# Two-layer transformer block on 8 cores: the first feed-forward by token tiles, with the rounding constant taken off on the way out of PSUM; POOL's key and value splits in the second attention, the rotary tables in the first

## The chip, the cores and the metric

The kernel runs as one program on all 8 cores of one Trainium2 chip. Each core has its own TensorE (PE in the profile), VectorE (DVE), ScalarE (ACT), GpSimd (POOL) and SyncE (SP, which only issues transfers here). The batch is 4 sequences of 256 tokens; two cores share a sequence, and each of them computes both 128-token tiles of it up to the second attention's keys and queries, and its own 128 output tokens from there on. The metric is the device time in microseconds of the slowest core.

## What is computed, cut to what matters

```python
x = x + L0_xattn(layernorm(x), ctx)        # first attention, 32 heads of 8
x = x + L0_ffn(layernorm(x))               # first feed-forward: the part that changes
x = x + L1_xattn(layernorm(x), ctx)        # second attention, 256 context keys + 256 own
x = x + L1_ffn(layernorm(x))               # mixture with low-rank experts

def activation_quant(x):                   # one scale for each token
    scale = 127 / clip(max(abs(x), axis=-1), 1e-5)
    return clip(round(x * scale), -128, 127) / scale
def bitlinear(x, w): return activation_quant(x) @ weight_quant(w).T   # weights -1, 0, 1 times a mean
L0_ffn = bitlinear(silu(bitlinear(x, w1)) * bitlinear(x, w2), w3)     # 256 -> 704 -> 256
```

Everything outside the quantised layers is done to nearly float32 accuracy: a float32 operand is split in place into two bf16 halves (high and low), and three products stand for one. POOL makes most of those low halves (`split_in_place`, L826: word minus its high half).

## The kernel before, in words

The program is a row of blocks (`nc.Block()`), one for each layer, with a barrier of all engines between two blocks; inside a block each engine has its own hand-written order and waits on semaphores. PSUM is seen as four pairs of banks, `p.pair[0..3]`, 1,024 float32 wide each.

**First attention** (`first_attention`). SP issues the weight loads in the order WVC, WKC, w12, w3, WK, WV, WQ, the rotary tables `ropeK` and `ropeQ`, `qkw`, and later WO, WA, WG. POOL splits the weights in that order as they land. PE ends with the output projection (L676) and then with `context_value(p, pe, 1)` (L841, six matmuls), the second token tile of the second attention's context values; DVE ends with the residual sum (L505) and the layer norm's statistics (L507).

**First feed-forward** (`first_ffn`), both token tiles t = 0, 1. It is interleaved with preparations for the second attention: PE computes context keys (L854), the mean squares of the keys (`context_means`, L870), and the scales spread over a bank (`context_scales`, L891); DVE builds a diagonal (`diagonals`, L882 and L884) and scales the keys (`context_keys_out`, L897); POOL splits the values and the keys (`context_gpsimd`).
The layer's own chain is: DVE normalises (L109), takes the largest magnitude (L738), quantises (L744: multiply and add MAGIC = 1.5 * 2^23, which rounds) and takes MAGIC off again into bf16 (L746); PE transposes four bf16 blocks (L785); DVE copies them out of PSUM (L751); PE makes gate and up of tile 0, then of tile 1, into `G[t]` and `U[t]` (L796, one signal `s_a` for each tile); ACT takes Silu of the gate (L724); DVE multiplies by up (L757), and when both tiles are done it takes the maxima of both in one instruction (L759), three small steps (L760 to L762), quantises each tile (L764) and takes MAGIC off into bf16 (L767); PE transposes (L806), ACT copies to SBUF (L728), PE makes the down projection (L811), DVE adds it to X (L773) and takes statistics (L775).
PE is filled with matmuls on zeros (`keep_warm`, L85): four before the transposes, 13 after the scales.

**Second attention** (`second_attention`). PE opens with seven fillers, then transposes the normalised input (L1189). DVE multiplies the five rotary tables by the norms' weights (L1065), then goes on with the low half of the transposed input (L1067). POOL waits for the rotated keys (`s_kt`). The scores (L1246) wait for `ctx_ktlo`, the products with the values for `ctx_vlo`.

## Time and profile before

| | us |
|---|---|
| three runs | 208.14, 210.61, 211.41 (median 210.61) |
| the profiled execution | 209.9 |
| its slowest core, span | 208.1 |
| what lies around the span | 1.8 |
| spans of the eight cores | 203.4 to 208.1 |
| busy on the slowest core: PE, DVE, ACT, POOL | 185.0, 139.7, 95.9, 91.3 |

The profile is of one execution, and its page is that of core 7, the slowest. Times in the views are microseconds from the core's first instruction, the second number is how long the instruction or the merged run of instructions took. The granted clock is TensorE's: 1.0 is 2.4 GHz, 0.5 is 1.2 GHz. A row's end in square brackets tells how long the engine was idle before it and what released it. PE times are modelled at their ends, since matmuls overlap.

### The profile page before, as it was taken

To read this page: it belongs to the slowest core of one execution; us is meant where nothing else is said; L and a number is where in the kernel's file an instruction comes from. 1 tells how busy PE (TensorE), PEld (TensorE's weight loads), DVE (VectorE), ACT (ScalarE), POOL (GpSimd) and SP (SyncE) were. 2 spreads that over 40 slices of the span, in tenths; PEclk is the share of its full clock that TensorE was granted. 3 is DMA by queue.
4 is the path that set the end of the run, shared out by engine and by line. 5 is a ranking of instruction groups with operands and counts; after the bars stand their busy time and mean duration, and the time that the engine had idled before them with its cause. 6 is when DMAs were issued, how large, how long until landed. Compare 5 with 4: busy or idle time off the path is not lost.

```text
span 208.1 us, 3873 instructions; the slowest of 8 cores (203.4 to 208.1 us)
## 1 busy us (share of the span) xinstructions
PE 185.0 (89%) x1516; PEld 132.3 (64%) x1516; DVE 139.7 (67%) x316; ACT 95.9 (46%) x197; POOL 91.3 (44%) x105
## 2 busy tenths in 40 slices
PE   7269699999899889759899988999899999999994
PEld 2158367655456644329793456777776997888872
DVE  4349787875794757876995658758564772865673
ACT  2011479955635621513537556564537474322220
POOL 8996066759400400300068999999970000000000
PEclk9757999999999958999996999999999999999999
DMA  5999999992000000039999100000000000000000
GB/s 113 245 287 302 320 297 298 298 306 95 2 3 0 0 0 0 3 83 260 298 304 335 61 3 0 3 0 0 3 2 0 3 3 0 0 3 2 3 0 25
DMA packets 11608, 20.61 MB, mean 99 GB/s; under 512 B 1732, under 2 KB 7494, under 8 KB 11334
## 3 DMA queue, kind: packets, MB, share of 16 engines
q1 hardware_dynamic: 10374, 19.48, 30.6%
q10 hardware_dynamic: 928, 0.79, 1.5%
q0 software_dynamic: 288, 0.10, 0.5%
q8 instruction: 12, 0.20, 0.4%
q14 instruction: 6, 0.05, 0.1%
HBM read 20.33 MB, written 0.13 MB: 98 GB/s over the span
## 4 chain that ended last, share of the span: by engine, by line
PE 38%; DVE 9%; ACT 7%; issue 2%; DVEq 0%
PE d L1652 9%; PE d L1667 4%; PE c L1271 3%; PE c L1246 3%; ACT E L1016 3%; PE c L1303 3%; PE d L1601 2%; DVE ropeT L1117 2%; PE d L1587 1%; PE c L1258 1%; PE d L85 1%; ACT ropeT L1024 1%; PE d L1661 1%; PE c L1225 1%; PE c L1290 1%
## 5 line engine op out<-in xcount | busy, mean ns | idle before, releaser
L826 POOL TENSOR_TENSOR kv_room<-kv_room 128x512 bf16<-128x512 f32 x6 | 6.6, 1118 | 46.6 <-DVE kv_room L1093 17.0
L463 DVE TENSOR_REDUCE NM<-pair 128x2 bf16<-128x512 f32 (+1 forms) x24 | 15.8, 687 | 5.2 <-PE pair L578 3.1
L1652 PE MATMUL d<-zm,WB 128*128 128x256 bf16 x168 | 19.3, 273 | 0.0
L1652 PEld LDWEIGHTS d<-zm,WB 128*128 128x128 bf16 x168 | 16.3, 98 | 1.9
L1016 ACT ACTIVATE E<-c,bias,rq 128x512 f32<-128x512 f32 x16 | 12.3, 774 | 5.5 <-DVE bias L1108 5.5
L1246 PE MATMUL c<-kv_room,QT 128*128 128x512 bf16 x48 | 14.6, 423 | 0.1
L1117 DVE TENSOR_TENSOR ropeT<-c,ropeT 128x512 bf16<-128x512 f32 x16 | 10.7, 684 | 5.6 <-ACT ropeT L1024 5.6
L826 POOL TENSOR_TENSOR WB<-WB 128x448 bf16<-128x448 f32 x16 | 14.3, 937 | 0.0
L1024 ACT ACTIVATE ropeT<-c 128x512 bf16<-128x512 f32 x16 | 9.2, 598 | 9.4 <-PE c L1258 9.4
L79 ACT ACT_TABLE_LOAD x8 | 10.3, 1283 | 3.5 <-issue 3.4
L1103 DVE TENSOR_REDUCE nm<-c 128x1 f32<-128x512 f32 x16 | 10.6, 681 | 1.5 <-PE c L1247 1.5
L1271 PE MATMUL c<-kv_room,ropeT 128*128 128x128 bf16 x144 | 10.1, 218 | 1.2 <-DVE ropeT L1117 1.2
L1271 PEld LDWEIGHTS c<-kv_room,ropeT 128*128 128x128 bf16 x144 | 8.9, 96 | 2.8 <-DVE ropeT L1117 1.8
L85 PE MATMUL pair<-warm 128*128 128x512 bf16 x31 | 9.1, 441 | 1.3 <-POOL warm L294 1.3
L1667 PE MATMUL d<-WQ,WDA 128*128 128x256 bf16 x84 | 10.3, 273 | 0.0
L1258 PE MATMUL c<-identf,E 128*128 128x128 f32 x64 | 9.1, 273 | 0.0
L388 ACT ACTIVATE kv_room<-pair 128x512 f32<-128x512 f32 x15 | 8.0, 618 | 2.5 <-PE pair L602 2.5
L1667 PEld LDWEIGHTS d<-WQ,WDA 128*128 128x128 bf16 x84 | 8.1, 98 | 1.2 <-DVE WQ L1544 0.2
L826 POOL TENSOR_TENSOR WO<-WO 128x4096 bf16<-128x4096 f32 x1 | 7.0, 7017 | 3.8 <-DMA WO<-WO_in 3.8
L826 POOL TENSOR_TENSOR WQ<-WQ 128x4096 bf16<-128x4096 f32 x1 | 7.0, 7017 | 3.5 <-DMA WQ<-WQ_in 3.5
L476 DVE CAST Qt<-pair 2x512 bf16<-2x512 f32 x8 | 5.6, 697 | 3.9 <-PE pair L592 3.8
L1246 PEld LDWEIGHTS c<-kv_room,QT 128*128 128x128 bf16 x48 | 4.9, 106 | 4.8 <-issue 1.3
(310 smaller groups left out, 477.3 us busy)
## 6 DMA issues: line engine op xcount, KB each, us to landing
WB<-WB_in SPq DMA_DIRECT2D x1, 3584.0 KB, 17.6
WQ<-WQ_in SPq DMA_DIRECT2D x1, 2048.0 KB, 16.2
WO<-WO_in SPq DMA_DIRECT2D x1, 2048.0 KB, 21.7
WG<-WG_in SPq DMA_DIRECT2D x1, 1792.0 KB, 16.5
WDA<-WDA_in SPq DMA_DIRECT2D x1, 1792.0 KB, 25.0
raw<-w12T_in SPq DMA_DIRECT2D x1, 1408.0 KB, 15.9
WA<-WA_in SPq DMA_DIRECT2D x1, 1024.0 KB, 23.8
WD<-WD_in SPq DMA_DIRECT2D x1, 896.0 KB, 20.4
```

The source lines that it names most:

```text
L85: pe.matmul(out, p.warm[:, 0:P], p.warm[:, :], start=True, stop=True)
L463: v.tensor_reduce(out, src, AX.X, ALU.max, negate=True).then_inc(s_fa, 1)
L826: return g.tensor_tensor(half(words, 1), words_f32(words), half(words, 0), ALU.subtract)
L1016: act.activation(E[:, u % 2, h, :], Sb(h)[:, :], ACT.Exp, bias=bias[:, u % 2, h:h + 1], scale=rq[:, 1, REP1 * u + h:REP1 * u + h + 1], acc ...
L1024: act.activation(PTs[:, i % 4, 0, :], turned(u, k)[:, :], ACT.Copy).then_inc(s_phi, 1)
L1103: ch.add(v.tensor_reduce(nm[:, u % 2, h:h + 1], Sb(h)[:, :], AX.X, ALU.max, negate=True))
L1117: v.tensor_tensor(PTs[:, i % 4, 1, :], turned(u, k)[:, :], PTs[:, i % 4, 0, :], ALU.subtract).then_inc(s_plo, 1)
L1246: pe.matmul(Sb(h)[:, :], half(QT[:, REP1 * u + h, :, :], x), half(p.KT[:, u, :, :], y), start=(i == 0), stop=False)
L1258: mm = pe.transpose(turned(u, k)[:, h * P:(h + 1) * P], E[:, u % 2, h, k * P:(k + 1) * P], p.identf[:, :])
L1271: mm = pe.matmul(bank[6][:, h * P:(h + 1) * P], PTs[:, i % 4, x, h * P:(h + 1) * P], half(p.V[:, k, u * HD1:(u + 1) * HD1, :], y), start=( ...
L1652: mm = pe.matmul(lora(m, w), half(p.WB[:, w, t, m * P:(m + 1) * P, :], x), zm[:, y, w, t, :], start=(i == 0), stop=(i == 3 * ET1 - 1))
L1667: mm = pe.matmul(ranks(t), half(p.WDA[:, m, t * P:(t + 1) * P, :], x), HW[:, y, m, :], start=(m == 0 and i == 0), stop=(m == MT1 - 1 and i ...
```

## The change

In the feed-forward each token tile now goes its own way. Gate and up have separate signals (`s_g`, `s_u`), so that Silu of a tile starts after its gate. The maximum, the three small steps and the quantisation are done for a tile as soon as its product is there. MAGIC stays on the quantised values: they are transposed as float32, and taken off on the way out of PSUM, by DVE for the input (`hqT`, one instruction for each tile) and, for the hidden values, by ACT for four of the six blocks (Identity with bias `less` = -MAGIC) and by DVE for the other two. The two steps L746 and L767 and the copy L751 are gone. The down projection goes to `G[t]` instead of `U[t]`, as the transposes now fill `U[t]`. The two `context_keys_out` stand between the two tiles' last steps. The fillers after the scales are 8 and, behind tile 0's transposes, 4; six more stand at the block's end.
`context_value(p, pe, 1)` moves from the end of the first attention to the head of PE's order here. POOL has only one small memset in this block: its two value splits and two key splits (`context_gpsimd`) go to the head of the second attention's POOL order, behind `s_xn`. The five table products go from DVE in the second attention to POOL in the first, between the splits of WQ and WO.

```diff
-                split_weights(p, g, "WVC WKC WK WV WQ WO WA")
+                split_weights(p, g, "WVC WKC WK WV WQ")
+                g.wait_ge(p.loaded["rope"], 32)
+                g.wait_ge(p.loaded["qkw"], 16)
+                for table, w in ((p.ropeK[:, 0, :], 1), (p.ropeK[:, 1, :], 1), (p.ropeQ[:, 0, :], 0), (p.ropeQ[:, 1, :], 0), (p.ropeQ[:, 2, :], 2)):
+                    g.tensor_scalar(table, table, p.qkw[:, w:w + 1], None, ALU.mult).then_inc(p.tables, 1)
+                split_weights(p, g, "WO WA")
...
-                context_value(p, pe, 1)
...
+        turned = [U[1][:, 512 * t:512 * t + KD * P] for t in range(TB)]
+        front = 4
...
-                context_gpsimd(p, g)
+                g.memset(less[:, :], -MAGIC).then_inc(s_less, 1)
...
-                    act.wait_ge(s_a, t + 1)
+                    act.wait_ge(s_g, t + 1)
                     act.activation(sil[:, t, :], G[t][:, 0:HID0], ACT.Silu, scale=sa[:, 0, t:t + 1]).then_inc(s_sil, 1)
...
                 for t in range(TB):
                     act.wait_ge(s_ht, t + 1)
-                    src = G[t][:, 0:HT0 * 64].bitcast(BF16).rearrange("p (k n) -> p k n", n=P)
-                    act.activation(h2T[:, t, :, :], src, ACT.Copy).then_inc(s_h2T, 1)
+                    act.activation(h2T[:, t, 0:front, :], U[t][:, 0:front * P].rearrange("p (k n) -> p k n", n=P), ACT.Identity, bias=less[:, 0:1]).then_inc(s_front, 1)
...
                 for t in range(TB):
-                    ch.add(v.tensor_scalar(q[:, t, :], p.xn[:, t, :], qs[:, 0, t:t + 1], MAGIC, ALU.mult, ALU.add))
-                ch.wait()
-                v.tensor_scalar(hq[:, :, :], q[:, :, :], MAGIC + 127.0, MAGIC, ALU.min, ALU.subtract).then_inc(s_hq, 1)
+                    v.tensor_scalar(q[:, t, :], p.xn[:, t, :], qs[:, 0, t:t + 1], MAGIC, ALU.mult, ALU.add).then_inc(s_q, 1)
                 ch.link(v.tensor_scalar(qs[:, 1, :], am[:, :], 1.0 / 127.0, None, ALU.mult))
                 for i in range(2):
                     v.tensor_scalar(sa[:, i, :], qs[:, 1, :], p.mean[:, i:i + 1], None, ALU.mult).then_inc(s_sa, 1)
-                v.wait_ge(s_tr, 1)
-                v.tensor_copy(hqT[:, :, :], turned.rearrange("p (k n) -> p k n", k=KD)).then_inc(s_hqT, 1)
+                for t in range(TB):
+                    v.wait_ge(s_tr, t + 1)
+                    v.tensor_scalar(hqT[:, :, t * P:(t + 1) * P], turned[t].rearrange("p (k n) -> p k n", k=KD), MAGIC + 127.0, MAGIC, ALU.min, ALU.subtract).then_inc(s_hqT, 1)
...
                 for t in range(TB):
+                    peak, inv, up, down = (hm[:, i, t:t + 1] for i in range(4))
                     v.wait_ge(s_sil, t + 1)
-                    ch.add(v.scalar_tensor_tensor(h[:, t, :], U[t][:, 0:HID0], sa[:, 1, t:t + 1], sil[:, t, :], ALU.mult, ALU.mult))
-                ch.wait()
-                ch.link(v.tensor_reduce(hm[:, 0, :], h[:, :, :], AX.X, ALU.max, apply_absolute_value=True))
-                ch.link(v.tensor_scalar(hm[:, 0, :], hm[:, 0, :], 1e-5, None, ALU.max))
-                ch.link(v.reciprocal(hm[:, 1, :], hm[:, 0, :]))
-                ch.link(v.tensor_scalar(hm[:, 2, :], hm[:, 1, :], 127.0, None, ALU.mult))
+                    v.wait_ge(s_u, t + 1)
+                    ch.link(v.scalar_tensor_tensor(h[:, t, :], U[t][:, 0:HID0], sa[:, 1, t:t + 1], sil[:, t, :], ALU.mult, ALU.mult))
+                    ch.link(v.tensor_reduce(peak, h[:, t, :], AX.X, ALU.max, apply_absolute_value=True))
+                    ch.link(v.tensor_scalar(peak, peak, 1e-5, None, ALU.max))
+                    ch.link(v.reciprocal(inv, peak))
+                    ch.link(v.tensor_scalar(up, inv, 127.0, None, ALU.mult))
+                    v.tensor_scalar(h[:, t, :], h[:, t, :], up, MAGIC, ALU.mult, ALU.add).then_inc(s_h2, 1)
+                    ch.add(v.tensor_scalar(down, peak, 1.0 / 127.0, p.mean[:, 2:3], ALU.mult, ALU.mult))
                 for t in range(TB):
-                    ch.add(v.tensor_scalar(h[:, t, :], h[:, t, :], hm[:, 2, t:t + 1], MAGIC, ALU.mult, ALU.add))
+                    if t == 1:
+                        v.wait_ge(p.loaded["qkw"], 16)
+                        context_keys_out(p, v, 0, CS[0])
+                    v.wait_ge(s_ht, t + 1)
+                    v.tensor_scalar(h2T[:, t, front:HT0, :], U[t][:, front * P:HT0 * P].rearrange("p (k n) -> p k n", n=P), MAGIC + 127.0, MAGIC,
+                                    ALU.min, ALU.subtract).then_inc(s_back, 1)
...
-                for t in range(TB):
                     v.wait_ge(s_y, t + 1)
-                    v.scalar_tensor_tensor(p.X[:, t, :], U[t][:, 0:D], hm[:, 3, t:t + 1], p.X[:, t, :], ALU.mult, ALU.add).then_inc(s_x, 1)
+                    v.scalar_tensor_tensor(p.X[:, t, :], G[t][:, 0:D], hm[:, 3, t:t + 1], p.X[:, t, :], ALU.mult, ALU.add).then_inc(s_x, 1)
                     v.wait_ge(s_x, t + 1)
                     ch.add(v.bn_stats(p.ln_stats[:, t, :], p.X[:, t, :]))
+                    if t == 0:
+                        context_keys_out(p, v, 1, CS[1])
...
+                context_value(p, pe, 1)
                 context_keys(p, pe, 1)
                 context_means(p, pe)
-                keep_warm(p, pe, p.pair[3][:, 0:512], 4)
-                pe.wait_ge(s_hq, 1)
-                for k in range(KD):
-                    for t in range(TB):
-                        mm = pe.transpose(turned[:, k * S + t * P:k * S + (t + 1) * P], hq[:, t, k * P:(k + 1) * P], p.identb[:, :])
-                mm.then_inc(s_tr, 1)
-                pe.wait_ge(s_hqT, 1)
+                keep_warm(p, pe, p.pair[1][:, 512:1024], 4)
+                for t in range(TB):
+                    pe.wait_ge(s_q, t + 1)
+                    for k in range(KD):
+                        mm = pe.transpose(turned[t][:, k * P:(k + 1) * P], q[:, t, k * P:(k + 1) * P], p.identf[:, :])
+                    mm.then_inc(s_tr, 1)
                 pe.wait_ge(p.ctx_sems["rms"], 1)
...
+
+                def gate_or_up(t, o, dst, done):
+                    for n0, n1 in ((0, 512), (512, HID0)):
+                        for k in range(KD):
+                            mm = pe.matmul(dst[:, n0:n1], hqT[:, k, t * P:(t + 1) * P], p.W12[:, k, o + n0:o + n1], start=(k == 0), stop=(k == KD - 1))
+                    mm.then_inc(done, 1)
...
                 for t in range(TB):
+                    pe.wait_ge(s_hqT, t + 1)
                     if t == 1:
...
-                        for n0, n1 in ((0, 512), (512, HID0)):
...
-                                mm = pe.matmul(dst[:, n0:n1], hqT[:, k, t * P:(t + 1) * P], p.W12[:, k, o + n0:o + n1],
-                                               start=(k == 0), stop=(k == KD - 1))
-                    mm.then_inc(s_a, 1)
+                    gate_or_up(t, 0, G[t], s_g)
+                    gate_or_up(t, HID0, U[t], s_u)
                 for t in range(TB):
                     pe.wait_ge(s_sil, t + 1)
                     context_scales(p, pe, t, CS[t])
-                keep_warm(p, pe, G[0][:, 0:512], 13)
+                keep_warm(p, pe, G[0][:, 0:512], 8)
                 for t in range(TB):
                     pe.wait_ge(s_h2, t + 1)
                     for k, n in blocks:
-                        mm = pe.transpose(G[t][:, 0:HT0 * 64].bitcast(BF16)[0:n, k * P:(k + 1) * P], h2[:, t, k * P:k * P + n], p.identb[:, :])
+                        mm = pe.transpose(U[t][0:n, k * P:(k + 1) * P], h[:, t, k * P:k * P + n], p.identf[:, :])
                     mm.then_inc(s_ht, 1)
+                    if t == 0:
+                        keep_warm(p, pe, G[0][:, 0:512], 4)
                 for t in range(TB):
-                    pe.wait_ge(s_h2T, t + 1)
+                    pe.wait_ge(s_front, t + 1)
+                    pe.wait_ge(s_back, t + 1)
                     for k, n in blocks:
-                        mm = pe.matmul(U[t][:, 0:D], h2T[0:n, t, k, :], p.W3[0:n, k, :], start=(k == 0), stop=(k == HT0 - 1))
+                        mm = pe.matmul(G[t][:, 0:D], h2T[0:n, t, k, :], p.W3[0:n, k, :], start=(k == 0), stop=(k == HT0 - 1))
                     mm.then_inc(s_y, 1)
+                keep_warm(p, pe, U[0][:, 0:512], 6)
...
 def context_gpsimd(p, g):
+    for c in range(2):
+        split_in_place(g, p.KT[:, 2 * c:2 * c + 2, 0:T1, :]).then_inc(p.ctx_sems["ktlo"], 1)
     for t in range(TB):
-        g.wait_ge(p.ctx_sems["vout"], t + 1)
         split_in_place(g, p.V[:, t, :, :]).then_inc(p.ctx_sems["vlo"], 1)
-    for c in range(2):
-        g.wait_ge(p.ctx_sems["kt"], c + 1)
-        split_in_place(g, p.KT[:, 2 * c:2 * c + 2, 0:T1, :]).then_inc(p.ctx_sems["ktlo"], 1)
...
         @block.gpsimd
         def _(g):
+            g.wait_ge(s_xn, 1)
+            context_gpsimd(p, g)
...
-            v.wait_ge(p.loaded["rope"], 32)
-            v.wait_ge(p.loaded["qkw"], 16)
-            for table, w in ((CK, 1), (SK, 1), (CQ, 0), (SQ, 0), (SQ2, 2)):
-                v.tensor_scalar(table, table, p.qkw[:, w:w + 1], None, ALU.mult).then_inc(s_tab, 1)
+            v.wait_ge(p.tables, 5)
             v.wait_ge(s_hhi, 1)
             v.tensor_tensor(hT[:, 1, :, :], bank[0][:, :].rearrange("p (k n) -> p k n", k=KD), hT[:, 0, :, :], ALU.subtract).then_inc(s_hlo, 1)
-            v.wait_ge(s_tab, 5)
```

## Rows read from the trace of the kernel before

**Rows 1.** The page, part 2 (clock granted) and part 5 (one group of transposes), core 7.

```profile
PEclk9757999999999958999996999999999999999999
...
L1258 PE MATMUL c<-identf,E 128*128 128x128 f32 x64 | 9.1, 273 | 0.0
```

**Rows 2.** Spans and granted clock by core: the three the argument uses.

```profile
core 0: 206.7 us, clock 0.967
core 1: 207.4 us, clock 0.951
...
core 7: 208.1 us, clock 0.951
```

**Rows 3.** Timeline of core 6, end of first attention and front of the feed-forward.

```profile
67.42 1.51 PE L841 MATMUL pair<-WVC,CTS 128*128 128x512 bf16 x6
...
68.08 0.43 DVE L507 BATCH_NORM_STATS2 ln_stats<-X 128x6 f32<-128x256 f32 x1
...
69.24 2.20 POOL L826 TENSOR_TENSOR kv_room<-kv_room 128x512 bf16<-128x512 f32 x2 [16.89 <-POOLq L271]
69.25 0.25 DVE L92 BATCH_NORM_AGGREGATE ln_mv<-ln_stats 128x2 f32<-128x6 f32 x2 [0.75 <-PEq L271]
...
70.06 1.51 DVE L109 TENSOR_SCALAR xn<-X,ln_mv,ln_rs 128x256 f32<-128x256 f32 x2
...
70.56 1.90 PE L870 MATMUL pair<-mean,PT 128*128 128x1 f32 x16
...
72.33 1.02 PE L85 MATMUL pair<-warm 128*128 128x512 bf16 x4
...
74.51 0.42 DVE L751 COPY hqT<-pair 128x512 bf16<-128x512 bf16 x1
```

**Rows 4.** Same timeline of core 6, from the first matmul of gate and up.

```profile
75.00 2.56 PE L796 MATMUL pair<-W,hqT 128*128 128x512 bf16 x16 [0.52 <-DVE hqT L751]
75.08 1.22 DVE L884 TENSOR_TENSOR kv_room<-identf,krms 128x1024 f32<-128x1024 f32 x1
76.46 0.85 ACT L724 ACTIVATE sil<-pair,sa 128x704 f32<-128x704 f32 x1 [2.17 <-PE pair L796]
...
77.42 2.00 DVE L757 SCALAR_TENSOR_TENSOR h<-pair,sa,sil 128x704 f32<-128x704 f32 x2 [1.12 <-ACT sil L724]
...
79.46 1.62 DVE L759 TENSOR_REDUCE hm<-h 128x2 f32<-128x1408 f32 x1
...
81.72 1.08 DVE L764 TENSOR_SCALAR h<-h,hm 128x704 f32<-128x704 f32 x2
82.84 0.96 DVE L767 TENSOR_SCALAR h<-h 128x704 bf16<-128x704 f32 x2
...
83.97 1.40 DVE L897 SCALAR_TENSOR_TENSOR kv_room<-PT,qkw,pair 128x512 f32<-128x512 f32 x2
84.08 1.51 ACT L728 ACTIVATE h2T<-pair 128x768 bf16<-128x768 bf16 x2 [5.64 <-PE pair L806]
...
84.95 1.80 PE L811 MATMUL pair<-W,h2T 128*128 128x256 bf16 x12 [0.34 <-ACT h2T L728]
...
86.79 0.48 DVE L773 SCALAR_TENSOR_TENSOR X<-pair,hm,X 128x256 f32<-128x256 f32 x1
...
87.31 0.43 DVE L775 BATCH_NORM_STATS2 ln_stats<-X 128x6 f32<-128x256 f32 x1
...
88.86 0.74 DVE L109 TENSOR_SCALAR xn<-X,ln_mv,ln_rs 128x256 f32<-128x256 f32 x2
```

**Rows 5.** Timeline of POOL alone, core 7: one wait for a weight.

```profile
43.99 7.02 POOL L826 TENSOR_TENSOR WO<-WO 128x4096 bf16<-128x4096 f32 x1 [3.78 <-DMA WO<-WO_in]
```

**Rows 6.** Timeline of core 7, the feed-forward at the lower granted clock.

```profile
74.11 4.88 PE L796 MATMUL pair<-W,hqT 128*128 128x512 bf16 x16 [0.52 <-DVE hqT L751]
...
79.91 0.95 DVE L757 SCALAR_TENSOR_TENSOR h<-pair,sa,sil 128x704 f32<-128x704 f32 x1 [1.25 <-ACT sil L724]
```

**Rows 7.** Timeline of core 1, the fillers that open the second attention.

```profile
88.59 3.15 PE L85 MATMUL c<-warm 128*128 128x512 bf16 x7 [1.30 <-PEq L705]
```

More of the change, by code:

```diff
@@ L165, in setup @@
     p.loaded = dict(zip(names, p.sems(p.top, " ".join("in_" + n for n in names))))
-    p.split_done, p.out_stored = p.sems(p.top, "split_done out_stored")
+    p.split_done, p.out_stored, p.tables = p.sems(p.top, "split_done out_stored tables")
     p.HAVE = {n: i + 1 for i, n in enumerate(EARLY + [n for n, *_ in LATE_PIECES])}
@@ L690, in first_ffn @@
         q = sb("q", [P, TB, D])
-        hq = sb("hq", [P, TB, D], BF16)
         hqT = sb("hqT", [P, KD, S], BF16)
@@ L695, in first_ffn @@
         hm = sb("hm", [P, 4, TB])
-        h2 = sb("h2", [P, TB, HID0], BF16)
+        less = sb("less", [P, 1])
         h2T = sb("h2T", [P, TB, HT0, P], BF16)
@@ L699, in first_ffn @@
         CS = [G[t][:, CH:2 * CH] for t in range(TB)]
-        turned = U[0][:, 512:768].bitcast(BF16)
-        (s_var, s_sd, s_xn, s_dch, s_hq, s_tr, s_hqT, s_a, s_sa, s_sil, s_h2, s_ht, s_h2T, s_y, s_x) = \
-            p.sems(c, "var5 sd5 xn5 dch5 hq5 tr5 hqT5 a5 sa5 sil5 h25 ht5 h2T5 y5 x5")
+        turned = [U[1][:, 512 * t:512 * t + KD * P] for t in range(TB)]
+        front = 4
+        (s_var, s_sd, s_xn, s_dch, s_less, s_q, s_tr, s_hqT, s_g, s_u, s_sa, s_sil, s_h2, s_ht, s_front, s_back, s_y, s_x) = \
+            p.sems(c, "var5 sd5 xn5 dch5 less5 q5 tr5 hqT5 g5 u5 sa5 sil5 h25 ht5 front5 back5 y5 x5")
         blocks = [(k, min(P, HID0 - k * P)) for k in range(HT0)]
@@ L722, in _ @@
                 for t in range(TB):
[L723 removed]
+                    act.wait_ge(s_g, t + 1)
                     act.activation(sil[:, t, :], G[t][:, 0:HID0], ACT.Silu, scale=sa[:, 0, t:t + 1]).then_inc(s_sil, 1)
+                act.wait_ge(s_less, 1)
                 for t in range(TB):
                     act.wait_ge(s_ht, t + 1)
[L727 to L728 removed]
+                    act.activation(h2T[:, t, 0:front, :], U[t][:, 0:front * P].rearrange("p (k n) -> p k n", n=P), ACT.Identity, bias=less[:, 0:1]).then_inc(s_front, 1)
                 bring_table(p, act, ACT.Sqrt)
@@ L765, in _ @@
                 ch.wait()
                 for t in range(TB):
-                    v.tensor_scalar(h2[:, t, :], h[:, t, :], MAGIC + 127.0, MAGIC, ALU.min, ALU.subtract).then_inc(s_h2, 1)
-                ch.link(v.tensor_scalar(hm[:, 3, :], hm[:, 0, :], 1.0 / 127.0, p.mean[:, 2:3], ALU.mult, ALU.mult))
-                for i in range(2):
-                    context_keys_out(p, v, i, CS[i])
-                for t in range(TB):
                     v.wait_ge(s_y, t + 1)
-                    v.scalar_tensor_tensor(p.X[:, t, :], U[t][:, 0:D], hm[:, 3, t:t + 1], p.X[:, t, :], ALU.mult, ALU.add).then_inc(s_x, 1)
+                    v.scalar_tensor_tensor(p.X[:, t, :], G[t][:, 0:D], hm[:, 3, t:t + 1], p.X[:, t, :], ALU.mult, ALU.add).then_inc(s_x, 1)
@@ L790, in _ @@
                 for t in range(TB):
+                    pe.wait_ge(s_hqT, t + 1)
                     if t == 1:
                         pe.wait_ge(p.ctx_sems["rs"], 2)
-                    for o, dst in ((0, G[t]), (HID0, U[t])):
-                        for n0, n1 in ((0, 512), (512, HID0)):
-                            for k in range(KD):
-                                mm = pe.matmul(dst[:, n0:n1], hqT[:, k, t * P:(t + 1) * P], p.W12[:, k, o + n0:o + n1],
-                                               start=(k == 0), stop=(k == KD - 1))
@@ L978, in _ @@
             queries(1)
-            g.wait_ge(s_tab, 5)
+            g.wait_ge(p.tables, 5)
             turn_queries(2)
```

## Prediction

> **What bounds the kernel now.** I read the page first (its clock row), then the spans by core, then the timelines of the stage that changes, on several cores. The clock row of core 7 shows 5 and 8 tenths where the feed-forward runs [rows 1]: TensorE had 1.2 GHz there for some microseconds. The spans go up to 208.1, and the longest ones, of cores 7 and 1, have the lowest mean clock, 0.951 [rows 2]. So the metric, a slowest core, has two parts: the chain that all cores share, and what a stretch at the lower clock adds on single cores. The reader should take the chain from a core without such a stretch in this stage. I take core 6 [rows 3, 4].
>
> From the block's first instruction (DVE L92, 69.25) to the first gate matmul (75.00) are 5.75 us; from there, called g, to the end of the last statistics (87.31 + 0.43 = 87.74) are 12.74. Both are one chain, mostly DVE's: its maximum over both tiles (1.62), the quantisations (1.08) and the conversions (0.96) stand one behind the other while PE runs fillers.
>
> **The change, part by part, on core 6.**
>
> *Head of the block.* The barrier waits for the last engine. That is PE: L841 ends at 68.93 and the block begins 0.32 later; DVE's last L507 ends at 68.51 [rows 3]. With L841 moved, the barrier opens at 68.51 + 0.32 = 68.83, which is **0.42 earlier**.
>
> *PE's front.* Six more matmuls of 512 columns now stand ahead of L854. They take 1.51 from first start to last end, but the next matmul can start after 6 x 512 / 2.4 GHz = 1.28. L870 began 1.31 after the block's start [rows 3]; now it is 2.60. From L870's start to L85's start are 1.77, and four fillers issue in 4 x 0.215 = 0.86, so the transposes start at 5.23. DVE is not last any more: it reached L751 5.26 after the block's start, and of this 0.77 falls away (below), so it is ready by 4.5 at the latest. The transposes are float32 now. The nearest rows are float32 too: 273 ns for one [rows 1], about 0.11 apart if 128 columns pass twice, so two are done after 0.38, at 5.61. Then the new `hqT` instruction, 128x256 float32 out of PSUM. No row shows it. L751 (512 bf16) took 0.42, L773 (256 float32 and a second operand) 0.48 [rows 3, 4], half of L897's 0.70 is 0.35; I take 0.42, between 0.35 and 0.48. With 0.02 ahead and 0.07 behind, the gate starts at 6.12 instead of 5.75. Against the 0.42 won, g comes at 74.95 instead of 75.00: **0.05 earlier**. The head is a near tie: PE has taken DVE's place as the last to arrive.
>
> *POOL's splits out of this block.* L109 took 1.51 here, with POOL's L826 at work beside it, and 0.74 in the second attention with POOL idle [rows 3, 4]. So 0.77 comes off DVE's front; it is hidden now behind PE (above). The splits go behind `s_xn` of the second attention: four of 1.02 to 1.10 (2.20 for two in rows 3), 4.1 to 4.4 us, on a POOL that has nothing to do there before the rotated keys. Queued behind them are the own keys' splits, which come many microseconds later. I cost this at nothing; the cover is that wait. If a DVE instruction beside them were slowed as L109 was, it would cost up to 0.77; the one concerned is L1067, which reads 512 columns, one operand from PSUM, as L897 does in 0.70. The Trainium skill ("GPSIMD Engine Reference", 8. Key points) says that GpSimd shares its SBUF interfaces with VectorE, and that contention arises with VectorE instructions in a two-port mode or with two SBUF inputs. By that rule L1067 would be untouched, as in my sum, and the row of L109 agrees with its first case, 1.51 against 0.74.
>
> *Tables on POOL.* Five products of at most 256 columns between the splits of WQ and WO. POOL waits 3.78 there for WO [rows 5]. By WO's rate, 7.02 / 4096 us a column, they are 1.5 us for 896 columns; with a fixed 0.3 each, 3.0. Both fit into the wait. On DVE they lay in the wait for L1067. Nothing either way; without the wait POOL would be up to 3 us later with WO, which nothing needs before the second attention.
>
> *Gate to product.* L724 began 1.46 after g, behind eight matmuls; now it waits for four, which is 0.59 less (1,408 columns at 2.4 GHz): 0.87. Silu takes 0.85, and L757 began 0.11 behind it: the product starts at g + 1.83. DVE is free by then: L884 ended 1.79 after L751's start [rows 3, 4], which gives g + 1.64 behind the second `hqT`.
>
> *Per-tile chain.* Product 0.95; maximum over half of L759's elements, about 0.88 (1.62 is 1,408 elements at 0.96 GHz and 0.15 more); the three small steps 0.64 with their gaps (81.08 to 81.72); quantisation 0.54; gaps 0.04 [rows 4]. That is 3.05, ready at 4.88; tile 1 follows with 3.09: **7.97**. Before, the second tile's L767 ended at 83.80, which is 8.80. So splitting costs one more round of fixed prices (some 0.8), and the earlier start (0.6) and the lost conversion (0.96) more than pay for it.
>
> *Tail.* Tile 1's six float32 transposes start 0.10 later and take 5 x 0.11 + 0.27 = 0.82: 8.89. ACT's 512 columns take 0.60 (0.75 were for 768, half of L728's 1.51): 9.52. The down projection of one tile takes 0.82 and starts 0.11 later: 10.45. DVE meanwhile: back part of tile 0 from 8.00, 0.42; keys 0.70 (half of L897); back part of tile 1, done at 9.44; X of tile 0 from 9.65 to 10.13; statistics 10.60; keys again 0.70; X of tile 1 to 11.65; statistics **12.12**, where it was 12.74. The last part is all DVE; the second keys stand on the chain, since PE's result (10.45) is there first.
>
> *PE beside it.* Gates to 2.4, scales to 4.1, eight fillers to 5.8, transposes to 6.7, four fillers to 7.4; it waits 0.65 for 7.97 + 0.10. The last six fillers start at 10.45 and end by 11.9, ahead of 12.12.
>
> *Sum at full clock:* 0.05 + 0.62 = **0.67 us less** on each core.
>
> *At the lower clock* the new order loses less. From g to the end of the second product core 7 took 80.86 - 74.11 = 6.75 [rows 6], core 6 4.42 [rows 4]: 2.33 lost. Now only the four gate matmuls stand ahead of the chain, 0.6 more at half the clock; the rest hides behind DVE. Core 7 would come to 208.1 - 0.67 - 1.7 = 205.7.
>
> *The kernel.* Core 0, without a stretch here, comes to 206.7 - 0.67 = 206.0, core 1 to 206.7 if its stretch stays [rows 2]. Between them, 206.4. With the 1.8 around the span that is 208.2 against the profiled 209.9: 1.7 less. The median of the three runs lies 0.7 above the profiled one, which gives **208.9**.
>
> **The rivals.**
>
> *The closing fillers hold the barrier (slower).* They end ahead of DVE only at 2.4 GHz. Core 1 opened its second attention with seven fillers in 3.15, 0.43 each [rows 7]. At that clock six take 2.6; with a down projection 0.6 later PE ends at 10.45 + 0.6 + 2.6 = 13.65 instead of 12.43 with the barrier, and the seven that follow put the first transposes 1.4 later. Decisive is whether the six last longer than DVE's tail, 12.12 - 10.45 = 1.67. On core 1, which already pays the 1.4, it adds 1.2; on core 0, the full 1.5 + 1.4: 206.0 + 2.9 = 208.9, a median of 211.4. Against it: one core of eight had this stretch, and the fillers are there to keep the clock.
>
> *DVE's halves cost more than halves (the chain does not get shorter).* If the four instructions out of PSUM cost 0.70 each like L897 instead of 0.42, the front loses 0.28 and the tail 0.56: 0.84, and the 0.67 is gone. What remains is core 7's part; the slowest core stays about 207.4: a median of 209.9.
>
> *No core loses much.* If the busier PE of the front keeps the clock everywhere, core 1's loss goes too, and 206.0 or less is the slowest: with the calmest of executions a median of 207.3. Against it: the weak stretch, L870's one-column matmuls, is still there.
>
> **How the numbers follow.** My forecast 0.60; closing fillers 0.12 (211.4); dear halves 0.18 (209.9); none loses 0.10 (207.3). The three runs before differ by 3.3 us, so each case is blurred by more than a microsecond. The range that leaves out no more than 2 in 10 is 206.8 to 211.2. About 2%, 4.2 us, is what a measurement of this kernel can tell from no change: faster by more needs less than 206.4, beyond the last case, 0.07; slower by more needs over 214.8, two stretches on one core, 0.03; within 2%, 0.90.
>
> **What would show it.** In the new profile: the block's first DVE instruction 0.3 behind DVE's last L507, not behind PE; L109 at about 0.74; the transposes of `q` right behind the fillers, with DVE idle before `hqT`; the product of tile 0 about 1.8 behind the first gate matmul; DVE without idle time from there to the end of the block, about 12.1; POOL's four splits done before the rotated keys. I am wrong if ACT's or PE's part ends the block, if L1067 or the ropeT products take longer than before, or if a core at full clock has the same length in this block as before.

## The result, and the profile after

| | before | after |
|---|---|---|
| median of 20 runs each, us | 209.50 (207.94 to 211.41) | 207.82 (207.09 to 218.84) |
| ratio after to before | | **0.9935**, 95% interval 0.9915 to 0.9955 |
| the profiled execution, us | 209.9 | 207.99 |
| spans of the eight cores | 203.4 to 208.1 | 203.0 to 206.2 |

In some executions of most kernels the cores of one die, or of both, run several per cent longer at a lower granted clock; ratios, intervals and mean spans leave these out (three of the 20 after), and of the profiles only that of the kernel before with its splits moved is of such an execution.

The changed kernel is 0.65% faster, inside the 2% that the prediction called no change. The forecast of 208.9 against 210.6 is a ratio of 0.992; the 20 runs before have their median 1.1 below that of the three shown first, and the one after came out lower with it.

The page after, of its slowest core (6); the clock row has tenths of full speed in 40 slices of 5.16 us:

```profile
span 206.2 us, 3895 instructions; the slowest of 8 cores (203.0 to 206.2 us)
PE 183.4 (89%) x1521; PEld 133.0 (64%) x1521; DVE 139.4 (68%) x316; ACT 95.8 (46%) x197; POOL 94.6 (46%) x111
PEclk9855899999999999999999999999999999999999
```

The spans by core after, with the mean granted clock:

```profile
core 0: 204.4 us, clock 1.000
core 1: 204.8 us, clock 0.967
...
core 6: 206.2 us, clock 0.967
```

The clock row is to be read beside the one in [rows 1]. The 5s in its third and fourth digit are a stretch at 1.2 GHz early in the kernel; [rows 1] have one there too. From the feed-forward on (fourteenth digit) none is under 9, and the same holds for all eight cores of this execution. Core 1, at 0.951 in [rows 2], has 0.967 now.

Next the block itself, timeline of core 0 after (start, duration, engine, line; idle time and releaser in brackets), to be read beside [rows 3, 4]:

```profile
67.84 0.43 DVE L512 BATCH_NORM_STATS2 ln_stats<-X 128x6 f32<-128x256 f32 x1
68.58 0.25 DVE L92 BATCH_NORM_AGGREGATE ln_mv<-ln_stats 128x2 f32<-128x6 f32 x2 [0.32 <-PEq L271]
68.59 1.51 PE L857 MATMUL pair<-WVC,CTS 128*128 128x512 bf16 x6 [1.25 <-PEq L271]
...
69.40 0.74 DVE L109 TENSOR_SCALAR xn<-X,ln_mv,ln_rs 128x256 f32<-128x256 f32 x2
...
73.01 1.02 PE L85 MATMUL pair<-warm 128*128 128x512 bf16 x4
...
73.87 0.60 PE L794 MATMUL pair<-identf,q 128*128 128x128 f32 x4
74.29 0.76 DVE L754 TENSOR_SCALAR hqT<-pair 128x256 bf16<-128x256 f32 x2 [1.71 <-PE pair L794]
...
74.86 2.55 PE L802 MATMUL pair<-W,hqT 128*128 128x512 bf16 x16 [0.39 <-DVE hqT L754]
...
75.72 0.85 ACT L728 ACTIVATE sil<-pair,sa 128x704 f32<-128x704 f32 x1 [0.75 <-PE pair L802]
76.66 0.95 DVE L762 SCALAR_TENSOR_TENSOR h<-pair,sa,sil 128x704 f32<-128x704 f32 x1 [0.25 <-ACT sil L728]
...
79.14 0.59 DVE L767 TENSOR_SCALAR h<-h,hm 128x704 f32<-128x704 f32 x1
...
82.24 0.59 DVE L767 TENSOR_SCALAR h<-h,hm 128x704 f32<-128x704 f32 x1
...
82.86 0.42 DVE L774 TENSOR_SCALAR h2T<-pair 128x256 bf16<-128x256 f32 x1
...
83.79 0.69 ACT L732 ACTIVATE h2T<-pair,less 128x512 bf16<-128x512 f32 x1 [1.47 <-PE pair L818]
...
84.62 0.48 DVE L779 SCALAR_TENSOR_TENSOR X<-pair,hm,X 128x256 f32<-128x256 f32 x1 [0.35 <-PE pair L826]
...
85.40 1.47 PE L85 MATMUL pair<-warm 128*128 128x512 bf16 x6
...
86.64 0.43 DVE L781 BATCH_NORM_STATS2 ln_stats<-X 128x6 f32<-128x256 f32 x1
...
87.39 0.25 DVE L92 BATCH_NORM_AGGREGATE ln_mv<-ln_stats 128x2 f32<-128x6 f32 x2 [0.32 <-PEq L709]
...
90.39 0.69 DVE L1080 TENSOR_TENSOR hT<-c,hT 128x512 bf16<-128x512 f32 x1 [1.45 <-ACT hT L1004]
```

What to see: DVE starts 0.31 behind its own L512 (68.27), so PE no longer opens the block. DVE then waits 1.71 for PE's transposes; that is where PE has become the last. From 76.66 on DVE has only gaps of up to 0.35. The closing fillers end at 86.87, 0.20 ahead of DVE's 87.07. The block, from L92 to the next L92, lasts 18.81.

That length, taken on each core of the two profiled executions, with what follows (the second block's L92 to the end of the span), tells where the time went:

| | start of the block | block | rest | span |
|---|---|---|---|---|
| before, mean of 8 cores | 68.97 | 19.59 | 117.43 | 206.0 |
| before, cores 0, 2, 3, 6 | | 18.80 | 117.0 | |
| before, core 1; 4, 5, 7 | | 19.37; 20.40, 20.47, 21.31 | 118.8 (1), 118.6 (7) | |
| after, mean of 8 cores | 68.58 | 18.81 | 117.04 | 204.4 |

A core at 2.4 GHz throughout has the same block as before: 18.81 against 18.80. It gains only at the head, which ends some 0.4 earlier since `context_value` moved out of the first attention. Another 0.78 of the mean comes from the blocks with a stretch at 1.2 GHz, of which this execution has none, and 0.39 from such stretches behind the block: on core 1 right behind it [rows 7], on core 7 at 110 to 114. Of 1.56, three quarters is clock. The slowest core after is 6, and it is so because its feed-forward starts at 70.40, where core 2's starts at 67.13: what is left of the spread is made ahead of this block.

### The profile page after: what moved, and what is told of

The parts are those of the page before. It is cut to its first block, busy times and chain, and to the rows that moved or that the text cites. A ratio compares the mean times of both kernels' runs of the same rounds, so it can differ in the third digit from the quotient of the medians.

```text
span 206.2 us, 3895 instructions; the slowest of 8 cores (203.0 to 206.2 us)
## 1 busy us (share of the span) xinstructions
PE 183.4 (89%) x1521; PEld 133.0 (64%) x1521; DVE 139.4 (68%) x316; ACT 95.8 (46%) x197; POOL 94.6 (46%) x111
## 4 chain that ended last, share of the span: by engine, by line
PE 38%; DVE 9%; ACT 7%; issue 2%; DVEq 0%
PE d L1664 9%; PE d L1679 4%; PE c L1283 3%; ACT E L1032 3%; PE c L1315 3%; PE c L1258 2%; PE d L1613 2%; DVE ropeT L1129 2%; PE d L1599 1%; PE c L1270 1%; PE d L85 1%; ACT ropeT L1040 1%; PE d L1673 1%; PE c L1237 1%; PE c L1302 1%
## 5 line engine op out<-in xcount | busy, mean ns | idle before, releaser
L1258 PE MATMUL c<-kv_room,QT 128*128 128x512 bf16 x48 | 13.0, 388 | 0.1
L85 PE MATMUL pair<-warm 128*128 128x512 bf16 x36 | 10.8, 443 | 1.3 <-POOL warm L294 1.3
L372 ACT ACTIVATE Qt<-pair,cols 99x512 bf16<-99x512 f32 x8 | 5.6, 708 | 5.4 <-PE pair L539 5.4
```

What stands on the lines that cost most here:

```text
L85: pe.matmul(out, p.warm[:, 0:P], p.warm[:, :], start=True, stop=True)
L1258: pe.matmul(Sb(h)[:, :], half(QT[:, REP1 * u + h, :, :], x), half(p.KT[:, u, :, :], y), start=(i == 0), stop=False)
```

## Experiments

Ratios are to the kernel before, timed beside it each time, with 95% intervals. "Block" is the length above at full clock; g is the first gate matmul behind the block's start; WK is the first matmul on WK behind the second block's start.

Single profiles hold too few stretches at 1.2 GHz to compare kernels by, so I use a residue. "Chain" is what a core at full clock gains or loses against the kernel before by block, head (0.42) and WK (its distance to 3.83). "Mean core" is the measured difference of the mean span of a core, over executions timed side by side. What is left between them I put down to the clock, as what it gave (minus) or took; it also holds whatever else differed outside this block:

| kernel | chain | mean core | left |
|---|---|---|---|
| changed kernel | -0.41 | -1.28 | -0.87 |
| value product back | -1.35 | -2.00 | -0.65 |
| splits back | -0.12 | -0.56 | -0.44 |
| value product in the middle, timed twice | -1.76 | -2.26, -2.67 | -0.50, -0.91 |
| the same with one filler ahead | -2.22 | -2.44 | -0.22 |
| changed kernel, no closing fillers | -0.41 | -0.31 | +0.10 |
| before, value product moved | +0.03 | +0.26 | +0.23 |
| before, splits and tables moved | -0.78 | -0.82 | -0.04 |
| the same with four closing fillers | -0.78 | -1.52 | -0.74 |
| before, splits moved | +1.97 | +3.07 | +1.10 |
| changed kernel, tables back | +2.46 | +4.00 | +1.54 |

Such a difference has a standard error of 0.15 to 0.34. All six kernels with closing fillers and PE not stalled behind the barrier stand at -0.2 to -0.9, the three without at about zero, and the two in which PE stalls in the second attention lose by the clock. The mean granted clock of the same executions goes the same way: 0.983 with the changed kernel against 0.978 before, but 0.979 against 0.978 without the closing fillers and 0.965 against 0.978 with the tables back. It does not bear out every row: with the value product in the middle, timed first, it was 0.978 on both sides.

**One part undone: the value product.**

```diff
 first_attention, PE, after the output projection
+                context_value(p, pe, 1)
 first_ffn, PE
-                context_value(p, pe, 1)
                 context_keys(p, pe, 1)
```

> The changed kernel with the second tile's context values back at the end of the first attention. Theory (the head of the feed-forward has two feeders, and with the values there PE is the last): the block begins 0.4 us later than in the changed kernel, but the gate starts about 4.9 us after the block's start instead of 6.27, so the block from its first DVE instruction to the next block's is about 17.5 us instead of 18.81 at full clock, a net 0.9 us less; ratio to the kernel before about 0.989. Rival (the values' place is worth nothing, and DVE's order alone sets the block): the block stays 18.8 long and the kernel is 0.4 us slower than the changed one. On the clock: if the denser head kept TensorE at 2.4 GHz, cores at 1.2 GHz in the feed-forward come back here (3 of 8 before, none of 8 after).

Ratio 0.990 (0.9855 to 0.9945). Block 17.45, 1.36 shorter, with g at 4.92 instead of 6.27: the six matmuls of 512 columns in PE's front cost 1.35, more than the 1.28 at which I had priced them, since PE is the last engine there. The block starts 0.42 later. So the move wins 0.42 and pays 1.36: **0.94 lost** at full clock. The mean spans put it at 0.7 (-2.00 against -1.28 in the table), and the ratio alone, beside 0.9935 and, timed again, 0.989 for the changed kernel, could not tell. Beside the other edits it is the wrong move; they had shortened the block by 1.35 and carried it.

**Another undone: POOL's splits back in the feed-forward.**

```diff
 first_ffn, POOL
                 g.memset(less[:, :], -MAGIC).then_inc(s_less, 1)
+                context_gpsimd(p, g)       # with its waits on vout and kt
 second_attention, POOL
-            g.wait_ge(s_xn, 1)
-            context_gpsimd(p, g)
```

> The changed kernel with POOL's value and key splits back in the feed-forward. Theory: L109 takes 1.5 us again instead of 0.74, but DVE is not last in the head, so the gate starts within 0.05 us of where it did (6.27 after the block's start), the block stays 18.8, and the ratio to the kernel before stays 0.993 or 0.994. Rival (POOL's neighbourhood slows the tail too, or the 0.77 is on the chain): the block is 0.3 to 0.8 us longer, ratio 0.996 to 0.998.

Ratio 1.001 (0.9933 to 1.0087), block 19.10. L109 takes 0.73 here, not the 1.5 that I expected: the value split now meets L744, a step of two columns, which takes 0.99 where the like step behind it takes 0.17. It stays hidden all the same (g is 6.27 as in the changed kernel), but the end moved. Timeline of this kernel, core 3:

```profile
71.19 0.99 DVE L744 TENSOR_SCALAR am<-am 128x2 f32<-128x2 f32 x1
...
86.60 1.04 POOL L843 TENSOR_TENSOR kv_room<-kv_room 128x512 bf16<-128x512 f32 x1 [1.24 <-DVE kv_room L914]
86.95 0.43 DVE L782 BATCH_NORM_STATS2 ln_stats<-X 128x6 f32<-128x256 f32 x1
...
87.99 0.25 DVE L92 BATCH_NORM_AGGREGATE ln_mv<-ln_stats 128x2 f32<-128x6 f32 x2 [0.61 <-PEq L709]
```

DVE is done at 87.38, POOL's split of the second keys at 87.64, and the barrier opens 0.35 after that. With the keys written so late, the split belongs behind the barrier: 0.29 a core, a saving that the prediction had not seen.

**Single parts on the kernel before.** First the value product alone:

```diff
 kernel before: context_value(p, pe, 1) to the head of PE's order in first_ffn, nothing else
```

> The kernel before with one part of the change: the second tile's context values at the head of the feed-forward. Theory: the block begins 0.42 us earlier, but PE becomes the last feeder and the block is 0.4 us longer (19.2 instead of 18.8 at full clock), so at full clock nothing is gained. If the denser head is what keeps the clock, the stretches at 1.2 GHz (3 of 8 cores) go and the ratio is 0.995 to 0.997; if they go for another reason (the later part of the block), they stay and the ratio is 1.000.

Ratio 1.0014 (0.9957 to 1.0072). The block is 19.25, the head 0.42 earlier. One core of eight still has 20.93 and two have WK at 5.50: a fuller front alone does not remove the stretches at 1.2 GHz. Here the value move gains and pays about the same (+0.03); the 0.94 is its price only where the rest of the front has been shortened.

Then POOL's splits alone, and the changed kernel with only its tables put back. Both have POOL's splits and DVE's table products side by side:

```diff
 kernel before, POOL: context_gpsimd from first_ffn to second_attention, behind s_xn; tables stay on DVE
```

> The kernel before with one part of the change: POOL's splits at the head of the second attention. Theory: DVE is the last feeder there, so the whole 0.77 us of L109 comes off: the block is 18.0 us at full clock instead of 18.8, ratio about 0.996. The splits cost nothing in the second attention. Rival (they hold up the second attention, or the 0.77 is hidden): the block stays 18.8, or the second attention's first weights' product L1196 comes later than 3.77 us behind its block's start.

```diff
 changed kernel, tables from POOL's row of splits back to DVE in second_attention
-                    g.tensor_scalar(table, table, p.qkw[:, w:w + 1], None, ALU.mult).then_inc(p.tables, 1)
+                v.tensor_scalar(table, table, p.qkw[:, w:w + 1], None, ALU.mult).then_inc(p.tables, 1)
```

> The changed kernel with the five table products back on DVE in the second attention, beside POOL's splits. Theory from e4_before_splits_moved: a table product waits for the POOL split that is running, so the five take 3.5 to 4.5 us instead of 1.3, and L1067's product comes 2.7 us later: ratio 1.005 to 1.009. Rival (in e4 the clock or another thing delayed it): they take 1.3 us, ratio 0.993.

Ratios **1.0147** (1.0081 to 1.0212) and **1.018** (1.0049 to 1.0311): I had expected 0.996 for the first, with the splits at no cost, and 1.005 to 1.009 for the second. The second experiment undoes one part of the change, the place of the tables, and loses more than the whole change wins. Timeline of the kernel with the tables back, core 0:

```profile
86.15 0.25 DVE L92 BATCH_NORM_AGGREGATE ln_mv<-ln_stats 128x2 f32<-128x6 f32 x2 [0.32 <-PEq L704]
...
87.61 1.39 DVE L1076 TENSOR_SCALAR ropeK<-ropeK,qkw 128x256 f32<-128x256 f32 x2
...
87.78 4.12 POOL L837 TENSOR_TENSOR kv_room<-kv_room 128x512 bf16<-128x512 f32 x4 [20.37 <-DVE xn L109]
88.45 0.60 ACT L999 ACTIVATE hT<-c 128x512 bf16<-128x512 f32 x1 [1.72 <-PE c L1200]
88.93 3.05 DVE L1076 TENSOR_SCALAR ropeQ<-ropeQ,qkw 128x128 f32<-128x128 f32 x3
92.01 0.69 DVE L1079 TENSOR_TENSOR hT<-c,hT 128x512 bf16<-128x512 f32 x1
...
92.85 4.11 PE L1207 MATMUL c<-hT,WK 128*128 128x256 bf16 x24 [4.44 <-DVE hT L1079]
```

Three products of 128 columns take 3.05, 1.02 each, just the length of one of POOL's splits (4.12 for four). In the kernel before, with POOL idle beside them (core 6), the groups took 0.61 (two) and 0.67 (three), or 0.22 for a product of 128 columns:

```profile
89.51 0.61 DVE L1065 TENSOR_SCALAR ropeK<-ropeK,qkw 128x256 f32<-128x256 f32 x2
90.04 0.67 DVE L1065 TENSOR_SCALAR ropeQ<-ropeQ,qkw 128x128 f32<-128x128 f32 x3
```

So each one that starts beside a split lasts until that split ends: the last three end 0.08 behind one of POOL's splits each, on every core. The low half of `hT` is then ready at 92.70, 6.55 after the block's start, and PE starts on WK at 6.70 instead of 3.84, on every core. The low half itself, with an operand in PSUM, takes 0.69 beside POOL's splits in the changed kernel (L1080 at 90.39 above). The Trainium skill ("GPSIMD Engine Reference", 8. Key points) puts contention with GpSimd at VectorE instructions in a two-port mode or with two SBUF inputs. The rows fit that: a table product in SBUF costs 0.08 for 128 columns more (0.30 against 0.22), or 0.6 ns a column, about half of the 1.15 that the maximum needs (L759, 1.62 for 1,408 [rows 4]), and it is the one that waits, while L1080 does not. Which mode it ran in, no row shows.

The delay is 2.86 and core 0's rest is 121.1 instead of 117.0, 4.1 more. The same kernel and core by stretches (busy time of PE, PEld, DVE, ACT, POOL, then granted clock, DMA share, GB/s) shows where the rest went:

```profile
86.00:88.00 2.00, 1.85 (x9) 0.86 (x10) 1.45 (x7) 0.29 (x1) 0.22 (x1) 1.00 0.43 52
88.00:92.80 4.80, 0.41 (x4) 0.17 (x2) 4.67 (x5) 0.60 (x1) 3.90 (x4) 0.94 1.01 384
92.80:97.00 4.20, 4.15 (x28) 3.20 (x29) 0.74 (x2) 0.60 (x2) 0.00 (x0) 0.67 1.00 285
```

PE was busy for 0.41 of 4.80, and the work behind that was granted 0.67: 24 matmuls of 256 columns took 4.11, where they take 2.78 in the changed kernel. A stall of PE is paid twice here. The kernel before with its splits moved alone has the same: WK at 6.58 on all cores.

**Both of these together on the kernel before,** so that only the order by token tiles, the value move and the closing fillers are missing:

> The kernel before with POOL's splits moved and the tables on POOL in the first attention; the feed-forward's own order is the old one. Theory: block 18.0 us at full clock (0.77 less, as in e4_before_splits_moved), and the second attention's first weights' product 3.84 us behind its start, not 6.58: ratio about 0.996. Against e1_value_back (17.45) this leaves 0.55 us for the token tiles. The stretches at 1.2 GHz stay as often as before (13 of 48 cores of the undisturbed runs of before had one beyond the first attention), which puts the ratio above that of e1 by more than 0.3%.

Ratio 0.9941 (0.9878 to 1.0004), block 18.02, g 4.96, WK 3.83. Against 18.80 the 0.77 of L109 shows on the path, where DVE is still the last. The order by token tiles then is the difference from 18.02 to the first experiment's 17.45: **0.57**.

**The closing fillers.** The changed kernel without them, and the old order with four:

```diff
 changed kernel, PE, after the down projection
-                keep_warm(p, pe, U[0][:, 0:512], 6)
```

> The changed kernel without its last six fillers in the feed-forward. At full clock both theories expect the same: block 18.8 us, since PE's fillers end 0.3 us ahead of DVE. Theory (the closing fillers keep TensorE's clock over the tail): of the eight profiled cores one or more shows 1.2 GHz from the down projection on, with a block 0.6 us longer and the next block's first weights' product (L1208) 5.5 us behind its start instead of 3.84, as on core 1 before and on two cores of e3_before_value_moved; ratio 0.994 to 0.998. Rival (the clock stays for another reason, such as the shorter gaps between the tiles' work): no such core, ratio 0.993.

```diff
 kernel before with splits and tables moved, PE, after the down projection
+                keep_warm(p, pe, G[0][:, 0:512], 4)
```

> The kernel of e9_before_both_moved (the feed-forward's old order, splits and tables moved) with four closing fillers. It measures what the token tiles are worth without the rest. Theory: block 18.0 us at full clock and no core at 1.2 GHz over the block's end (one of eight in e9, four of eight in e5_no_closing), ratio 0.992; the token tiles with the values out of the head (17.45) are then worth 0.55 us, and the whole of the change without them would have been as fast as the change. Rival (the old order loses the clock anyway): stretches as in e9, ratio 0.994 or more.

Without them the ratio is 1.0004 (0.9944 to 1.0063), with a block still of 18.81. Four cores of eight have WK at 4.6 to 5.2 and a rest of 118.4 to 119.2. The same stretches of core 0, first the changed kernel, then the one without closing fillers:

```profile
70.00:86.00 16.00, 15.10 (x96) 9.60 (x95) 13.06 (x34) 7.99 (x12) 0.00 (x0) 1.00 0.00 1
86.00:90.00 4.00, 3.13 (x16) 1.23 (x13) 2.19 (x8) 0.60 (x2) 0.98 (x1) 1.00 0.35 73
90.00:96.00 6.00, 4.77 (x56) 4.53 (x56) 3.23 (x5) 2.06 (x4) 3.06 (x4) 1.00 1.01 327
```

```profile
70.00:86.00 16.00, 13.27 (x81) 8.11 (x80) 12.94 (x32) 7.39 (x11) 0.00 (x0) 1.00 0.00 0
86.00:90.00 4.00, 3.14 (x11) 1.55 (x11) 1.18 (x6) 0.89 (x2) 2.28 (x3) 0.63 0.73 227
90.00:96.00 6.00, 5.20 (x44) 4.25 (x45) 2.41 (x4) 1.20 (x2) 1.76 (x2) 0.68 1.02 352
```

Up to 86.00 both have 1.00. The block ends at 87.39 in the first and at 86.09 in the second, so the two lower rows are not the same work: the second kernel is 1.3 further on in them. In it PE stood idle for 1.92 ahead of the barrier, where the fillers had been. It is then granted 0.63 and 0.68, and does 44 matmuls in the last row where the other does 56, though it started on them earlier. The timeline of this core without the closing fillers has both ends of it; in the changed kernel the same 24 matmuls on WK take 2.78:

```profile
86.09 2.28 PE L85 MATMUL c<-warm 128*128 128x512 bf16 x7 [1.92 <-PEq L709]
...
90.80 4.25 PE L1207 MATMUL c<-hT,WK 128*128 128x256 bf16 x24 [1.57 <-DVE hT L1079]
```

In the old order four closing fillers bring the ratio from 0.9941 to **0.9885** (0.9847 to 0.9924), with the block unchanged at 18.02; one core of eight still had 19.47, with a stretch at 1.2 GHz at the block's end, which I had not expected. In both orders the fillers are worth 0.7 to 1.0 a core by the table, with a standard error of about 0.3.

**A place where the value product costs nothing.** In the changed kernel it takes the place of six of the eight fillers behind the scales, into a free part of PSUM:

```diff
 changed kernel, first_ffn, PE
-                context_value(p, pe, 1)                        # head of the block
...
-                keep_warm(p, pe, G[0][:, 0:512], 8)
+                context_value(p, pe, 1, G[0][:, 0:CH])
+                keep_warm(p, pe, G[1][:, 0:512], 2)
 ACT, between Silu and the copies of h2T
+                context_value_out(p, act, 1, G[0][:, 0:CH])
```

> The changed kernel with the second tile's context values in the place of six of the eight fillers behind the scales, into the half bank that those fillers wrote; ACT copies them out between Silu and the hidden values. Theory: both gains at once. The block begins as early as in the changed kernel (0.4 us earlier than in e1_value_back) and is as short as e1's, 17.45 instead of 18.81; ratio about 0.987. Rival (something in the middle is on the path: ACT's extra copy or the bank): the block is longer than 17.6.

> The kernel of e6_value_middle once more, since few undisturbed executions stood behind its ratio: block 17.45 us again, ratio 0.986 to 0.989, and below that of the changed kernel beside it by 0.5 to 0.7%.

Ratios 0.9893 (0.9765 to 1.0021) and, timed anew beside the changed kernel, **0.9836** (0.9778 to 0.9893), each from three executions only. Block 17.46 with the head as early as after the change: 1.35 off the block and nothing given back. Timeline of core 0:

```profile
76.52 1.51 PE L859 MATMUL pair<-WVC,CTS 128*128 128x512 bf16 x6
...
77.87 0.59 PE L85 MATMUL pair<-warm 128*128 128x512 bf16 x2
78.07 0.60 ACT L866 ACTIVATE kv_room<-pair 128x512 f32<-128x512 f32 x1 [2.85 <-PE pair L859]
```

The changed kernel again, timed beside these, and the variant above with one filler instead of four ahead of the transposes:

> The changed kernel itself, to stand beside the next three on the same chip: ratio to the kernel before 0.993, block 18.8 us.

> The kernel of e6_value_middle with one filler instead of four ahead of the input's transposes. Theory: PE is last there even now, by about 0.6 us, so the gate starts at about 4.3 instead of 4.92 and the block is 16.8 us; ratio 0.984 if the clock stays. Rival (the fillers are what the clock needs there): one or more of the eight cores has 1.2 GHz at the gate, and its block is longer than 17.4.

The changed kernel came to 0.989 (0.985 to 0.993), the variant with one filler to 0.9859 (0.9818 to 0.990), a median of 206.49. Its block is 17.00, another 0.46 less and not 0.6 as expected, and two cores of eight had 17.9 with a stretch at 1.2 GHz inside the block; the clock's share is down to -0.22 in the table. Beside each other:

| timed side by side | ratio | mean span of a core |
|---|---|---|
| changed kernel | 0.989 | 204.37 |
| old order, splits and tables moved, four closing fillers | 0.9885 | 204.12 |
| value product in the middle, one filler ahead | 0.9859 | 203.21 |
| value product in the middle | 0.9836 | 202.97 |

The last two can't be told apart by time: their intervals overlap, and their mean spans differ by less than the error. The last is 1.4 us a core below the changed kernel. Its interval still overlaps that of the changed kernel (up to 0.9893), so against it the shorter block and spans say more than the ratios.

## Why the prediction came out as it did, step by step

- **Block start 0.42 earlier:** held. The barrier opens 0.31 behind DVE's L512.
- **Gate at 6.12 behind the start:** it was 6.27 on six cores; on cores 2 and 4 the first recorded matmul is at 6.49, but the group has 15 records instead of 16 on core 2 and the block is as long, so a record is missing there. PE was the last as forecast, with 1.71 idle on DVE. `hqT` took the 0.42 that I gave it; the 0.15 are 0.06 ahead of the transposes (5.29 for 5.23), 0.02 ahead of `hqT` and 0.08 more between its end (74.71) and the first gate matmul. So the gate came 0.10 later than before, not 0.05 earlier.
- **L109 0.77 faster, hidden:** held (0.74, g set by PE).
- **Product 1.83 behind g; h ready at 4.88 and 7.97:** measured 1.80, and (79.14 + 0.59) - 74.86 = 4.87 and (82.24 + 0.59) - 74.86 = 7.97.
- **Tail, 12.12:** 87.07 - 74.86 = 12.21. ACT's 512 columns with a bias took 0.69, not 0.60; the rival of dear halves fell, since DVE's parts out of PSUM took 0.42 each, not 0.70. ACT's 0.09 did not reach the end, since DVE came to the last sum (86.13) well behind PE's result (85.40). The 0.09 of the chain lies at the first sum: DVE waited 0.35 there for PE's down projection of tile 0, which stands behind tile 1's transposes, and began it 9.76 behind g instead of 9.65. So the last part is not all DVE, as I had it.
- **The sum, 0.67 a core at full clock:** 0.42 less 0.01, so 0.4. The two misses above took 0.15 and 0.09 of it. This is the term that was mis-sized: the block was to be 0.25 shorter and is 0.01 longer. That a core at full clock has the same length in this block as before was one of my own signs of being wrong, and it came about.
- **The lower clock:** I took 1.7 from core 7 for its block and left core 1 its stretch. Both went, with those of cores 4 and 5: 1.17 of the mean 1.56 in the profiled executions, 0.87 of 1.28 in the table. The rival "no core loses much", at 207.3, describes the cores best; I gave it 0.10. That the total agrees (208.9 over 210.6, against 0.9935) is thus partly luck: too much from the chain, too little from the clock.
- **Closing fillers:** I counted them at nothing, and gave their holding the barrier 0.12. They end 0.20 ahead of DVE, and they are worth money: without them the ratio is 1.0004. A stretch that they prevent costs 1.3 to 2.1 (rests of 118.4 to 119.2 against 117.04).
- **Tables on POOL, "nothing either way":** this reasoning failed, though the sum did not feel it. On POOL they took 3.6, above my bound of 3.0 (rows below), and still fitted the wait for WO. But their removal from DVE is what makes the next item true; without it the ratio is 1.018 instead of 0.9935.
- **POOL's splits "at nothing":** true only with the tables gone. I looked for a DVE instruction beside the splits and named L1067, which reads PSUM and was unharmed; the ones that would have been hit stood right ahead of it, and I had just crossed them out. Also missed: 0.29 from POOL's late end in the feed-forward, in the new order.

Timeline of POOL after, core 6, where the tables stand between two splits, the second of which had been waiting 3.78 [rows 5]:

```profile
31.93 7.02 POOL L842 TENSOR_TENSOR WQ<-WQ 128x4096 bf16<-128x4096 f32 x1 [4.10 <-DMA WQ<-WQ_in]
38.93 1.83 POOL L342 TENSOR_SCALAR ropeK<-ropeK,qkw 128x256 f32<-128x256 f32 x2
40.74 1.75 POOL L342 TENSOR_SCALAR ropeQ<-ropeQ,qkw 128x128 f32<-128x128 f32 x3
42.47 7.01 POOL L842 TENSOR_TENSOR WO<-WO 128x4096 bf16<-128x4096 f32 x1
...
90.84 4.04 POOL L842 TENSOR_TENSOR kv_room<-kv_room 128x512 bf16<-128x512 f32 x4 [20.38 <-DVE xn L109]
```

Open: what keeps the gate at 2.4 GHz in the new order. In the profiled executions, stretches at 1.2 GHz inside the block were on 3 of 8 cores before and on none in any kernel with four fillers ahead and the new order; but two kernels in the old order (splits moved, with and without the tables) also had none, while one of them with closing fillers had one core again. Eight cores of one execution are too few to tell. The stretch at 110 to 114 that core 7 had before was absent in the profile after, but came back on single cores in others (cores 4 and 6 with the value product in the middle, at 106 to 111), so it is not the change that removed it.

A form of the change with the second keys scaled in the second attention was not tried.

## What to carry to other kernels

Split a change of several parts into its parts before believing any of them: here one part lost 0.94 us beside the others, which won it back, and moving POOL's splits without the tables cost 3 us a core. Work that has to go somewhere goes in the place of fillers, not ahead of the engine that is last to arrive. Where a core's clock falls behind a stall, the stall is paid twice, so a few fillers at the end of a block can be worth more than a shorter chain: 0.7 to 1.0 here, against the chain's 0.41.

## What the runs showed of the hardware that I had not expected

- A DVE `tensor_scalar` in SBUF that starts beside a running POOL `tensor_tensor` ends with it: 1.02 for 128 columns instead of 0.22, and 0.99 for two columns. Not every DVE instruction waits: with the splits back in the feed-forward, the reciprocal L98 ran inside a split in 0.17, and the low half (L1080), with an operand in PSUM, took its usual 0.69.
- POOL's own `tensor_scalar` takes 0.92 for 128x256 float32 and 0.58 for 128x128, which by an estimate from these two is about 0.25 and 2.6 ns a column; from its splits' rate I had worked out at most 3.0 for the five, and they took 3.58.
- ACT out of PSUM with a bias and Identity: 0.69 for 512 columns, where a copy of as many took 0.60.
- The low half of `hT` (L1080) starts 3.00 behind the block's start instead of 2.93, 0.10 behind ACT instead of 0.03, on all eight cores. What makes the 0.07 stays open: on core 1 before, the same instruction started 0.03 behind ACT after an idle time of 2.0, so the length of DVE's idle time is not it.
